# Moving the weight splits, the bias rows, the last token step and two groups of transposes in a vision-tower kernel

## What was changed

Six things are done. (1) The squares of the gate and up weights are taken two at the end of each trip, with four pieces ahead of the first split trip. (2) The projection weights and the first shared expert's weights are split by ScalarE (high) and VectorE (low) rather than by GpSimd; the copy of the spread matrix and the product of heads and temperatures move into the token steps. (3) GpSimd adds the bias to one image's rows once that image's output weights are scaled, and VectorE waits for one image's bias tiles at a time. (4) The last step of each half runs bank by bank, and ScalarE evacuates each bank when it is done. (5) The projection of image 0 uses three banks and starts ahead of the class rows; only groups 0 and 1 are transposed before it. (6) Groups 2 and 3 are transposed, and their low columns made on VectorE from PSUM, inside the loop over the images, between the logits and the output product.

```diff
@@ gpsimd
-            pool.wait_ge(s_qkvup, 1)
-            nc.gpsimd.tensor_scalar(qkv_raw[:], qkv_raw[:], qkv_up[:], 1.0, ALU.mult, ALU.mult).then_inc(s_qkv16, 1)
-            ...
-            nc.gpsimd.tensor_tensor(qkv16[:, 1], qkv_raw[:, 0], qkv16[:, 0], ALU.subtract).then_inc(s_qkv16, 1)
-            nc.gpsimd.tensor_tensor(qkv16[TAIL:, 2], qkv_raw[TAIL:, 1], qkv16[TAIL:, 2], ALU.subtract).then_inc(s_qkv16, 1)
-            for g in range(1, B):
-                low_columns(0, g)
             pool.wait_ge(s_attnw, 16 * 5)
             for g in range(B):
                 pool.wait_ge(s_xn, g + 1)
+                pool.wait_ge(s_wo, 2 * g + 2)
                 for t in tiles_of(g, False):
                     nc.gpsimd.tensor_tensor(h_res[0:r, t], h_res[0:r, t], bias_sb[0:r, :], ALU.add).then_inc(s_hb, 1)
-            for p in range(ROW_PIECES):
-                split_high(0, p, s_split[0])
-            for p in range(ROW_PIECES):
-                split_tail(0, p, s_split[0])
@@ scalar
             def half_rows(half):
-                act.wait_ge(s_used, STEPS * (half + 1))
-                for j in evacuated[half]:
+                for n, j in enumerate(evacuated[half]):
+                    if n < HT_ - 1:
+                        act.wait_ge(s_bank, half * (HT_ - 1) + n + 1)
+                    else:
+                        act.wait_ge(s_used, STEPS * (half + 1))
+            def qkv_high(k):
+                nc.scalar.activation(qkv16[:, 2 * k], qkv_raw[:, k], ACT.Copy, scale=qkv_up[:]).then_inc(s_qkvhigh, 1)
+            def first_shared_high(k):
+                for p in range(ROW_PIECES):
+                    to = tail(0, p) if k else halves(0, p)[0]
+                    nc.scalar.activation(to, sh_raw[0][:, k, p * PIECE:(p + 1) * PIECE], ACT.Copy, scale=w_up[:]).then_inc(s_shhigh, 1)
...
-                norm_piece(piece + 1 + more)
+                for n in range(2):
+                    norm_piece(EARLY_PIECES + 2 * (trip - WARM) + n)
+                elif trip in (QKV_FROM + 4, QKV_FROM + 5):
+                    qkv_high(trip - QKV_FROM - 4)
...
-            for g in range(1, B):
-                attention_columns(0, range(2 * g - 2, 2 * g), False)
-                norm_columns(0, g)
+            norm_columns(0, 1)
+            for g in range(2, B):
+                attention_columns(0, [2 * g - 2, 2 * g - 1])
+                deviations(0, g)
             exponentials(0)
-            with act.Fori(0, B - 1) as b:
+            for b in range(B - 1):
                 attention_columns(b + 1)
                 exponentials(b + 1)
+                if b + 2 < B:
+                    norm_columns(0, b + 2)
+                    first_shared_high(b)
@@ vector
+            def qkv_low(k):
+                nc.vector.scalar_tensor_tensor(out=qkv16[rows, 1 + k], in0=qkv_raw[rows, k], scalar=qkv_up[rows], in1=qkv16[rows, 2 * k],
+                                               op0=ALU.mult, op1=ALU.subtract).then_inc(s_qkvlow, 1)
...
+                if trip == QKV_FROM + 2:
+                    nc.vector.tensor_copy(spread_r[:], spread_sb[:])
+                if trip == QKV_FROM + 5:
+                    qkv_low(0)
+                if trip == QKV_FROM + 6:
+                    qkv_low(1)
...
+            normalise(0, 2)
             softmax(0)
-            dve.wait_ge(s_hb, NT)
             for b in range(B - 1):
                 attend(b, then=lambda: norms(b + 1))
                 softmax(b + 1)
+                if b + 2 < B:
+                    low_columns(b + 2)
+                    if b + 3 < B:
+                        normalise(0, b + 3)
+                    first_shared_low(b)
                 if b > 0:
                     attended_stats(b - 1)
                 attended(b)          # now begins with dve.wait_ge(s_hb, 1 + (b + 1) * TPB)
@@ tensor, the last step of a half
-                for which in range(2):
-                    for j in range(HT_):
-                        for low, w_low in ((0, 0), (0, 1), (1, 0)):
+                for which, j in [(which, j) for j in evacuated[half] for which in range(2)] if last else itertools.product(range(2), range(HT_)):
+                    for low, w_low in ((0, 0), (0, 1), (1, 0)):
+                    if last and which == 1 and j != evacuated[half][-1]:
+                        ins.then_inc(s_bank, 1)
@@ tensor, the attention
+            project(0, [0, 1])
             project_class()
-            for g in range(1, B):
-                project(0, range(2 * g - 2, 2 * g), True)
-                transposed_tokens(0, g)
+            transposed_tokens(0, 1)
+            project(0, range(2, CH))
             logits(0, False)
             for b in range(B - 1):
+                pe.wait_ge(s_xl0, 1 + (b + 2) * TPB)
                 for c in range(CH):
                     project(b + 1, [c])
                     spread_pi(b, [c])
                 logits(b + 1)
+                if b + 2 < B:
+                    transposed_tokens(0, b + 2)
                 attention_out(b)
```

More of the change, by code:

```diff
@@ L1 @@
+import itertools
 from contextlib import ExitStack
@@ L136, in vit_tower @@
         root, o = at("root", [P, 1], o)
+        root_, o = at("exp_of_eps", [P, 1], o)
         w_up, o = at("w_up", [P, 1], o)
@@ L281, in vit_tower @@
         s_qkvup = sem("qkv_weight_scale_ready")
-        s_qkv16 = sem("qkv_weight_parts_made")
-        s_first = sem("first_group_low_columns_ready")
+        s_qkvhigh = sem("qkv_weight_high_parts_ready")
+        s_qkvlow = sem("qkv_weight_low_parts_ready")
+        s_bank = sem("token_bank_ready")
+        s_xl0 = sem("attention_low_columns_ready")
         s_w0 = sem("first_projection_copied")
@@ L404, in order, with place_of, transposed, head_bank @@
             return group * TPB + (group > 0 and n == 0)
-        def ring(n, at_):
-            return (at_ - (0 if n else TPB + 1)) % COLS
-        def bank(n, group, j):
+        def place_of(n, group, j):
             if n == 0:
[L413 to L417, removed]
+                return (6 + j // 2, j % 2 * WIDE) if group > 1 else (4 + (order(0, group) + j) % 4, 0)
+            return (6 if group > 0 else j % 2), 0
+        def transposed(n, group, j, r):
+            bank, col = place_of(n, group, j)
+            return ps[:, bank, col:col + 2 * r].rearrange("p (k n) -> p k n", k=2)
+        def head_bank(b, c):
+            return (0, 1, 3)[c % 3] if b == 0 else c % 2
         slots_of = [(0, 0), (0, 1)] + [(c, place_) for c in range(1, FC) for place_ in range(3)]
@@ L480, in _ @@
             spread_peaks(0, s_tpeak, token_peak, token_peaks, s_tpeakd)
+            for n in range(2, EARLY_PIECES):
+                sp.wait_ge(s_norm, n - 1)
+                sp.dma_start(stage[:, n % 2], gu_flat[:, n * NORM:(n + 1) * NORM]).then_inc(s_stage[n % 2], 16)
             load_x(range(XB + 1), slice(HALF, NX), s_x[2])
@@ L493, in _ @@
             sp.dma_start(bias_sb[:], b_out).then_inc(s_attnw, 16)
-            with sp.Fori(1, NORM_PIECES // 2) as i:
+            with sp.Fori(EARLY_PIECES // 2, NORM_PIECES // 2) as i:
                 for n in range(2):
@@ L502, in _ @@
             sp.wait_ge(s_hhalf, 2 * HT_)
-            sp.wait_ge(s_qkv16, QKV_STEPS)
-            load_gate_up(sh_raw[0], 0, s_shw[0], lambda: sp.wait_ge(s_xnp, 1))
+            sp.wait_ge(s_qkvlow, 2)
+            load_gate_up(sh_raw[0], 0, s_shw[0])
             sp.dma_start(sh_dn_sb[0][:], sh_dn[0]).then_inc(s_shw[0], 16)
+            sp.wait_ge(s_split[0], 2 * ROW_PIECES)
             for e in range(NE):
@@ L587, in _ @@
                     pool.dma_start(rows_x[NX:T, :], xn[0:B, CLS, :]).then_inc(s_rows, 16)
-                low_columns(1, g)
+                for j, t in enumerate(tiles_of(g, True)):
+                    at_, r = order(1, g) + j, tile_rows(t)
+                    pool.wait_ge(s_xnt, NT + at_ + 1)
+                    nc.gpsimd.tensor_tensor(x16[:, 1, :, columns(t)], cols_sb[:, at_ % COLS, :, 0:r], x16[:, 0, :, columns(t)],
+                                            ALU.subtract).then_inc(s_xl, 1)
             pool.wait_ge(s_rows, 16 * (B + 1))
@@ L601, in gather_rows, with split_high, split_tail @@
                     sx[:, j % 2], None, rows_x, bass.IndirectOffsetOnAxis(ap=token_at[:, j:j + 1], axis=0)).then_inc(s_sxe[j % 2], 16)
+            def split_high(p):
+                raw, (high, low) = sh_raw[1][:, 0, p * PIECE:(p + 1) * PIECE], halves(1, p)
+                nc.gpsimd.tensor_scalar(raw, raw, w_up[:], 1.0, ALU.mult, ALU.mult).then_inc(s_split[1], 1)
+                pool.wait_ge(s_split[1], 3 * p + 1)
+                nc.gpsimd.tensor_copy(high, raw).then_inc(s_split[1], 1)
+                pool.wait_ge(s_split[1], 3 * p + 2)
+                nc.gpsimd.tensor_tensor(low, raw, high, ALU.subtract).then_inc(s_split[1], 1)
+                pool.wait_ge(s_split[1], 3 * p + 3)
+            def split_tail(p):
```

(124 more changed lines are left out.)

67 lines of the change are left out of this document (14 added, 53 removed).

## What the kernel has to compute

```python
xb = 2.0 * jnp.pi * xyz[..., None] * freq_bands
feat = jnp.concatenate([jnp.sin(xb), jnp.cos(xb)], axis=-1).reshape(b, n, -1)
h = jnp.einsum('bnf,of->bno', feat, W)                    # 6912 features -> 192
h = concat([cls_tok, h])
# attention on layernorm(h)
w = (x @ w_qkv).reshape(b, n, h, -1).transpose(0, 2, 1, 3) # 12 heads of 64
norm = jnp.sqrt(jnp.sum(w * w, axis=2, keepdims=True))
logits = jnp.sum((w / norm) ** 2, axis=-1) * temp
Pi = softmax(logits)
dots = jnp.einsum('bhn,bhnd->bhd', Pi / sum(Pi), w * w)
out = -(w * Pi[..., None]) / (1.0 + dots)
h = h + out @ w_out + b_out
# experts on layernorm(h): 2 shared ones (halved), the best 2 of 8 routed ones, each down(silu(gate x) * (up x))
h = h + ffn(layernorm(h))
```

## The kernel as it stood

| what | before |
| --- | --- |
| median of 3 runs | 883.71 us (882.23 to 884.12) |
| the profiled execution, its own time | 885.41 us |
| its span in the trace | 883.3 us |
| busy: PE, DVE, ACT, POOL | 793.6, 532.7, 405.4, 153.0 us |
| mean granted TensorE clock | 0.961 of full speed |
| chain that ended last | PE 58%, DVE 23%, ACT 11%, issue 4%, POOL 2% |
| PE idle for the low feature parts (DVE split L907), 0 to 300 us | 22.2 us in 15 waits, the longest 6.8 us |
| PE busy in 280 to 300, 300 to 320, 320 to 340 us | 14.46, 12.13, 16.20 of 20 us each |
| granted clock in the same three stretches | 0.83, 0.91, 0.66 |

### One profiled run, no edit

One profiled execution on the slowest core, in us unless ns is written; L12 is line 12 of the kernel. 1 busy time (PEld: TensorE's weight loads), 2 busy tenths in 40 slices (PEclk: granted clock), 3 DMA queues, 4 the chain that ended last, 5 costly groups with the idle time before them and its releaser, 6 DMA issues.

```text
span 883.3 us, 14526 instructions
## 1 busy us (share of the span) xinstructions
PE 793.6 (90%) x5344; PEld 615.3 (70%) x5345; DVE 532.7 (60%) x960; ACT 405.4 (46%) x550; POOL 153.0 (17%) x175
## 2 busy tenths in 40 slices
PE   4998988898699669969997889999999999998998
PEld 4988888898699336658764546676767676765666
DVE  6698988898988866776269763333323232322434
ACT  5688878878686633411533552222222222221111
POOL 0000000000400392001401011115411111107600
PEclk9999999999899878977999989999999999998999
DMA  9631111122110900001993004111111111102201
GB/s 354 193 100 54 36 53 31 45 62 75 59 45 16 313 1 1 1 6 45 309 234 79 1 13 121 42 31 42 36 37 37 36 37 36 31 23 78 79 21 34
DMA packets 25749, 62.81 MB, mean 71 GB/s; under 512 B 4556, under 2 KB 13024, under 8 KB 25584
## 3 DMA queue, kind: packets, MB, share of 16 engines
q1 hardware_dynamic: 15296, 42.50, 16.8%
q0 software_dynamic: 4224, 10.58, 4.2%
q10 hardware_dynamic: 6192, 9.24, 2.9%
HBM read 54.69 MB, written 7.61 MB: 71 GB/s over the span
## 4 chain that ended last, share of the span: by engine, by line
PE 58%; DVE 23%; ACT 11%; issue 4%; POOL 2%; DMA 1%; SPq 0%; DVEq 0%; ACTq 0%; POOLq 0%
PE ps L1651 15%; PE ps L1664 9%; PE ps L1539 7%; PE ps L1372 6%; PE ps L1554 5%; PE ps L1487 4%; DVE split L907 4%; PE ps L1390 4%; ACT split L654 3%; PE ps L1658 3%; DVE feat L900 3%; DVE ex L1222 3%; ACT feat L645 3%; ACT ex L814 2%; PE ps L1434 2%
## 5 line engine op out<-in xcount | busy, mean ns | idle before, releaser
L1390 PE MATMUL ps<-w,split 128*128 (+1 forms) x1536 | 131.7, 248 | 22.3 <-DVE split L907 22.2
L1651 PE MATMUL ps<-ex,sx_t 128*128 x600 | 142.6, 379 | 4.8 <-issue 3.7
L1390 PEld LDWEIGHTS ps<-w,split 128*128 128x128 f16 x1536 | 127.2, 98 | 27.5 <-issue 22.9
L1372 PE MATMUL ps<-w_tok_sb,feat 128*128 (+1 forms) x704 | 119.4, 330 | 13.8 <-ACT feat L645 12.7
L1372 PEld LDWEIGHTS ps<-w_tok_sb,feat 128*128 128x128 f32 x704 | 115.8, 193 | 13.6 <-issue 12.4
L1539 PE MATMUL ps<-x,sh 128*128 128x512 f16 (+2 forms) x600 | 118.8, 342 | 0.0
L1296 DVE TENSOR_SCALAR sx_t<-ps 128x256 f16<-128x256 f32 x40 | 17.0, 425 | 152.8 <-PE ps L1644 152.8
L1651 PEld LDWEIGHTS ps<-ex,sx_t 128*128 128x128 f16 x600 | 58.4, 98 | 63.1 <-issue 10.6
L1554 PE MATMUL ps<-sh_dn,sh_h 128*128 128x192 f32 x384 | 75.7, 342 | 17.8 <-DVE sh_h L1229 17.0
L844 ACT COPY hid_t<-ps 128x768 f32<-128x768 f32 x40 | 31.9, 798 | 127.1 <-PE ps L1658 127.1
L907 DVE SCALAR_TENSOR_TENSOR split<-feat,split 128x2048 f16<-128x2048 f32 x32 | 73.1, 2288 | 21.8 <-ACT split L654 21.8
(11 more groups left out here) (215 smaller groups left out, 996.5 us busy)
## 6 DMA issues: line engine op xcount, KB each, us to landing
stage<-gu SPq DMA_DIRECT2D x36, 320.0 KB, 3.0
ex_raw<-gu SPq DMA_DIRECT2D x8, 768.0 KB, 21.2
ex_raw<-gu SPq DMA_DIRECT2D x16, 384.0 KB, 23.3
ex_dn_sb<-ex_dn SPq DMA_DIRECT2D x8, 576.0 KB, 13.5
x_sb<-x_t SPq DMA_DIRECT2D x8, 512.0 KB, 7.6
w_tok_sb<-w_tok ACTq DMA_DIRECT2D x1, 4032.0 KB, 17.6
slots_y<-sy ACTq DMA_DIRECT2D x40, 96.0 KB, 1.6
rows_x<-xn POOLq DMA_DIRECT2D x4, 512.0 KB, 6.7
```

The costliest lines, as they stand in the source:

```text
L1372: ins = mm(ps[:, j, 0:D], feat[slot_][:, which, j * P:(j + 1) * P], flat[:, bass.ds((3 * t + i) * 2 * D + which * D, D)], start=first and ...
L1390: ins = mm(ps[:, j, D:2 * D], split[i - 1][:, low, which, j * P:(j + 1) * P], weights(w_low, which), start=False, stop=last and which == 1 ...
L1651: ins = mm(ps[:, 3 * n + q, :], sx_t[n][:, x, k], ex16[:, bass.ds(e * SPLIT + at_, PIECE)], start=m == 0, stop=m == 4)
```

## Forecast, written ahead of the run

The prediction took TensorE to bound the kernel, with three gaps ahead of 340 us not its own. Gains of 5 + 4 + 5.4 + 2 less 1 and about 1 for spill made near 15 us: 869 us, range 862 to 877.

## Timing with the edit

Change in run time: -2.9%.

| what | before | after |
| --- | --- | --- |
| median | 883.85 us (882.23 to 884.12, 4 runs) | 857.84 us (854.76 to 859.75, 4 runs) |
| ratio | | 0.9706, 95% interval 0.9674 to 0.9738 |
| span of the profiled execution | 883.3 us | 857.4 us (its own time 859.75 us) |
| mean granted TensorE clock | 0.961 | 0.972 |

What follows compares the result with a forecast made beforehand.

Steps and rivals of the forecast that it cites:

- The term for GpSimd's split of the projection weights: Token steps: without GpSimd's split, VectorE's stretched phase operations and the 6.8 us wait for a low part ease, about 5 us back.
- The work that VectorE takes over: Token steps: low parts and the spread matrix's copy fall where TensorE is full later on, costing at most 1 us.
- The evacuation and the first group: Ahead of the projection: evacuation mostly hides under the last step, earlier projection and fewer transposes bring image 0's logits about 4 us nearer.
- The bias wait and the clock: Image 0: VectorE's first product no longer waits for the bias adds, 5.4 us; a higher clock may give another 2 us.
- the prediction's clock term: With less idling the TensorE clock, 0.66 in 320 to 340 us, may rise and give back another 2 us.
- The cost in the loop: Image loop: 2 x 1.1 us of transposes and about 5 us of VectorE work, mostly under the output product; about 1 us spills.
- The experts: The stretch after 420 us, claimed not to change.
- The way to the other side that the prediction named: Loop: VectorE's added work overflows the output products while the clock stays at half longer, eating all gains, ending near 886 us.

## Looking back

### Why the prediction was wrong

The direction was right; the size was not. The prediction gave 869 us with a range of 862 to 877 us, a gain of about 15 us, and 857.84 us were measured, a gain of 26.0 us. Nearly all of the 11 us between them lie in the token steps, for which the prediction had 4 us net: with only the squares of the weights taken in pairs and the split of the projection weights taken off GpSimd, the kernel took 869.04 us and gained 14.6 us.

**The main cause, which the prediction left out: where ScalarE's squares stand in the token steps.** The change takes the squares of the gate and up weights two at the end of a trip, and four of the 36 ahead of the first split trip. The prediction's sum had no term for it. Before, a square of 0.72 us stood between the two high feature parts of each trip, VectorE's low part waited for the second one, and TensorE waited for that. With the squares in pairs alone the kernel took 874.64 us, 8.3 us less, and TensorE's waits for low parts fell from 22.2 to 13.4 us. In the first half, where only the order changes, a trip fell from 14.69 to 13.97 us, the 0.72 us of one square. The waits had been in view: 22.2 us in 15 waits, of which the prediction priced only the longest, 6.8 us. The other 15.4 us were small waits of up to 1.9 us, about one a trip, each ended by VectorE's low part.

**The term for GpSimd's split of the projection weights was right in mechanism and mis-sized, and its worth hung on the first cause.** The prediction had about 5 us, from VectorE's phase operation at 2.45 us beside GpSimd and 1.28 us without. Its reading was right: five operations of VectorE there are stretched, by 4.8 us in all, and after the change the phase operation takes 1.28 us. But taken away alone, on the kernel before, the split was worth nothing that can be measured (ratio 1.0001, 0.9986 to 1.0017), as the squares went on holding the same trip to 16.98 us and the trips behind it, which had been full after the long wait, waited again. On top of the squares in pairs it was worth 6.3 us (0.9906 to 0.9835). The two together gave 14.6 us, about what the token steps gained by the whole change, with which they end 14.2 us earlier in the trace; the prediction had 4 us net for this stretch. One part of the size is that a wait costs more than itself: with the squares in pairs, behind a wait of 5.40 us the next 96 products took 10.52 us, and without it 8.13 us. The profile gives a granted clock of 0.91 in 200 to 240 us with the wait and 1.00 after the change, that is, TensorE spent some of it at 1.2 instead of 2.4 GHz after it had stood idle. The work that VectorE takes over was priced at 1 us at most and cost 1.5 us: the trip behind the copy of the spread matrix took 13.91 us and the one with the last low part 13.86 us, where a full trip takes 13.15 us.

**The evacuation and the first group: forecast 4 us, measured 2.0 us in the trace.** The prediction said that most of the evacuation of the last half would hide under the last token step, as it goes bank by bank. It did not. The wait of TensorE for it grew from 1.88 to 2.53 us, and the order by banks changed nothing in it: in the kernel with the squares, both splits and the bias wait changed but the banks in their old order it is 2.53 us too. ScalarE does start early, at 269.13 us with the last step ending at 270.21 us, but VectorE is still at the statistics and the normalisation of the first groups and comes to the banks at 271.50 us. It starts those statistics 4.6 us ahead of the end of TensorE's last step, once its last low part is made; before it was 5.6 us, and with the banks in their old order but the shorter token steps 4.6 us as well. At the switch between the halves the banks did save 0.7 us (a wait of 1.03 us became 0.32 us). Against that same kernel the projection ahead of the class rows and the two groups of transposes fewer bring the first logits 2.5 us nearer in the trace (21.27 instead of 23.80 us); it is not more, as TensorE then stands idle for 5.74 us ahead of the logits, where it was 1.68 us. That kernel took 860.56 us, so all that it leaves out, GpSimd's new place for its adds and the transposes in the loop among it, is worth 1.5 us by the ratios, which their intervals do not tell from nothing.

**The bias wait and the clock: forecast 5.4 and 2 us, found 8.5 us in the trace, by way of one more cause.** The prediction said that VectorE's first products of image 0 stood waiting for all 17 bias adds. That wait alone, replaced by one per image, gave 4.7 us (878.85 us). About 2 us of the 8.5 are the clock: the turn of image 0, from its first logits to those of image 1, took 24.81 us in the trace before at a granted clock of 0.75, and 22.75 or 22.76 us at 0.80 or 0.81 in three kernels where only the token steps had changed. That is the size of the prediction's clock term; whether less idling earned it was not shown. What the prediction did not price is that GpSimd's next work, the split of the shared expert's weights, slowed VectorE's second product of each pair, from 0.69 us to between 0.92 and 1.14 us in five of six. With that split moved as well the turn of image 0 came down from 24.81 to 16.71 us in the trace, and the kernel to 875.89 us (2 us less than with the wait alone, with overlapping intervals). The rows of before show which operation is hit, in the same microseconds:

```profile
319.52 1.13 DVE L1073 SCALAR_TENSOR_TENSOR scratch<-wp,w_sb 128x512 f32<-128x512 f32 x1
320.19 1.48 POOL L563 TENSOR_TENSOR sh<-sh_raw,sh 128x512 f16<-128x512 f32 x1
...
320.58 0.68 DVE L1072 TENSOR_TENSOR wp<-ps,w_sb 128x512 f32<-128x512 f32 x1
321.30 0.92 DVE L1073 SCALAR_TENSOR_TENSOR scratch<-wp,w_sb 128x512 f32<-128x512 f32 x1
321.77 1.01 POOL L559 TENSOR_SCALAR sh_raw<-sh_raw,w_up 128x512 f32<-128x512 f32 x1
...
322.15 0.68 DVE L1072 TENSOR_TENSOR wp<-ps,w_sb 128x512 f32<-128x512 f32 x1
322.84 0.61 POOL L561 CAST sh<-sh_raw 128x512 f16<-128x512 f32 x1
322.86 1.13 DVE L1073 SCALAR_TENSOR_TENSOR scratch<-wp,w_sb 128x512 f32<-128x512 f32 x1
```

The product that reads one operand from PSUM stays at 0.68 us beside GpSimd, and the one with both operands in SBUF goes to 1.13 us. The Trainium skill states this in "SBUF — State Buffer", section "Who interferes with whom": an instruction of VectorE with two SBUF inputs contends with a GpSimd instruction that reads SBUF, and one with at most one SBUF input, outside the two-port modes, does not. The trace agrees, with 1.13 against 0.69 us for the one and 0.68 us for the other in either case.

**The cost in the loop came out near the forecast.** Two groups of transposes, 1.1 and 1.75 us on TensorE, and VectorE's added work lengthen the stretch from the first logits of image 1 to the first expert product by 1.2 us in the trace, from 84.99 to 86.19 us; the prediction had 1 us. In four traces of kernels that do not change this stretch it took 84.7 to 85.1 us.

**The experts were said not to change, and gained 2.4 us in the trace.** Their code is the same. In the traces of the experiments this stretch took 465.8 us in two kernels and 463.7 to 464.0 us in the four others, with 465.8 us before and 463.4 us after, at a granted clock of 0.98 and 0.99. What decides between the two was not found, so these 2.4 us cannot be put down to the change.

The way to the other side that the prediction named, VectorE's added work spilling out of the output products while the clock stays low, did not come. In the turn of image 0 the projection products between two spread products take 1.25 us for five, where they had taken up to 2.36 us, and the granted clock over that turn rose from 0.75 to 0.81. In the turn of image 1 they take 1.25 us, as before.

### What to carry to other kernels

When an engine is fed by two others in turn, price the small regular waits as well as the longest one: moving a side job of 0.72 us from the middle of a trip in ScalarE's row to its end, and four of its 36 pieces ahead of the trips, took 8.8 of 22.2 us of waits away and gave 8.3 us. Two causes that delay the same trip do not add up: taking one away shows only what the other leaves, so a part that measures as nothing alone (here ratio 1.0001) may be worth 6.3 us once the other is gone. Before giving a step finer grain so that its evacuation can start early, look in the timeline whether the engine that evacuates is free then. When two traces are compared stretch by stretch, look first how far the same code differs from trace to trace: here by about 2 us each in the token steps, in one image's turn and in the experts.

### What the runs showed of the hardware that was not expected

- A stall of TensorE is paid again in the clock: after 5.40 us of waiting, 96 products took 10.52 us, where 8.08 us is usual. The price is not fixed: behind the same wait of 6.78 us they took 9.38, 9.47 and 10.85 us in three traces of the same code, behind one wait of 1.96 us 9.79 us, and behind another of 1.87 us 8.13 us.
- VectorE beside GpSimd: the operation with two SBUF inputs went from 0.69 to as much as 1.62 us for 128x512 and from 1.28 to as much as 2.55 us for 128x1024, while its neighbour that reads one operand from PSUM kept its 0.68 us. Operations with a single tensor input are not all spared: VectorE's TENSOR_SCALAR of 128x1024 went from 0.69 to 1.20 and 2.02 us, and from 0.75 to 1.31 us, while GpSimd split the projection weights. In the profile this shows as longer VectorE rows, and TensorE's wait behind them names VectorE.
